# A DLRM tower: ten hot tables instead of nine, layer 3 on VectorE, and the last step's layers by side

### What is the reference?

```python
e = stack([tbl_f[ids[:, f]] for f in range(26)], axis=1)      # 2048 samples, 26 tables of 1000 to 125000 rows x 128
combined = concatenate([dense[:, None, :], e], axis=1)        # (2048, 27, 128)
inter = einsum("bnd,bmd->bnm", combined, combined)[:, TRIU_I, TRIU_J]   # 351 pairs
h = concatenate([dense, inter, dense], axis=1)                # 607 wide
h = maximum(h @ W_top1 + b_top1, 0)                           # 512
h = maximum(h @ W_top2 + b_top2, 0)                           # 256
y = h @ W_top3                                                # (2048, 1), float32
```

### What does the change do?

The tenth smallest table (1250 rows, 10 chunks) becomes hot, so 16 tables are gathered, in four groups of four a side. The dense features come transposed from memory and are copied into `featT` and `denseT` by ScalarE. The places for raw tables go from five to three. Layer 2 is computed per side with the samples as output rows, and bias, ReLU and layer 3 are done by VectorE. In the last step, the layers are computed side by side. TensorE's loop begins at step 1 instead of 2. The diff, cut:

```diff
@@ sizes and order of the banks
-    GROUPS = [range(q, min(q + Q, NC)) for q in range(0, NC, Q)]
+    GROUPS = [range(q, min(q + Q, len(cold))) for q in range(0, len(cold), Q)]
...
     VISITS = [("cold", 0, 0), ("hot", 0, 0), ("cold", 0, 1), ("hot", 0, 1), ("cold", 0, 2), ("hot", 0, 2),
-              ("cold", 0, 3), ("cold", 0, 4), ("cold", 1, 0), ("hot", 0, 3), ("cold", 1, 1), ("hot", 0, 4),
-              ("cold", 1, 2), ("cold", 1, 3), ("cold", 1, 4)]
+              ("cold", 0, 3), ("hot", 0, 3), ("cold", 1, 0), ("hot", 0, 4), ("cold", 1, 1), ("hot", 0, 5),
+              ("cold", 1, 2), ("cold", 1, 3)]
...
-        RAW_PLACES = 5
+        RAW_PLACES = 3
...
-N_HOT = 9
+N_HOT = 10
@@ SyncE
+            def load_dense(i):
+                wait(sp, denseT_ready, i)
+                sp.dma_start(dense_in[:, :], dense[:, i * SB:(i + 1) * SB]).then_inc(dense_loaded, 16)
...
             for i in range(1, STEPS):
-                load_dense(i, 0)
-                load_ids(i, 0)
-                load_ids(i, 1)
-                load_ids(i, 2)
-                load_dense(i, 1)
-                load_ids(i, 3)
-                load_ids(i, 4)
+                load_dense(i)
+                for lot in range(NL):
+                    load_ids(i, lot)
@@ TensorE
             def transpose_pairs(i, side):
                 pe.wait_ge(pairs_ready, i * SIDES + (side + 1))
-                if side == 1:
-                    wait(pe, y_taken, i)
+                if side == 0:
+                    pe.wait_ge(y_ready, i + 1)
...
-            def layer2(i, m):
-                w = slice(m * P, (m + 1) * P)
+            def layer2(i, side):
                 for c in range(M1):
-                    if m == 0 and c % 2 == 0:
+                    if side == 0 and c % 2 == 0:
                         pe.wait_ge(hid1_ready, i * 2 + (c // 2 + 1))
-                    last = nc.tensor.matmul(hidden2_at(m), w2s[:, c, w], hid1[:, c, :],
+                    last = nc.tensor.matmul(hidden2_at(side), hid1[:, c, side * P:(side + 1) * P], w2s[:, c, :],
                                             start=c == 0, stop=c == M1 - 1)
...
-            def layer3(i):
-                pe.wait_ge(hid2_ready, i + 1)
-                for c in range(M2):
-                    last = nc.tensor.matmul(bankH[1][0:1, 0:SB], w3s[:, c:c + 1], hid2[:, c, :],
-                                            start=c == 0, stop=c == M2 - 1)
-                last.then_inc(y_full, 1)
+            def last_pairs(i, side):
+                pe.wait_ge(pairs_ready, i * SIDES + (side + 1))
+                for c in range(C):
+                    last = nc.tensor.transpose(bankT[2 - side][:, c * P:(c + 1) * P],
+                                               pairs[side][:, c * P:(c + 1) * P], ident[:, :])
+                last.then_inc(pairsT_full, 1)
+
+            def last_layer1(i, side):
+                if side == 0:
+                    pe.wait_ge(denseT_ready, i + 1)
+                    pe.wait_ge(y_ready, i + 1)
+                pe.wait_ge(pairsT_ready, i * SIDES + (side + 1))
+                b = slice(side * P, (side + 1) * P)
+                for m in range(M1):
+                    if m > 1:
+                        pe.wait_ge(last_hid1_ready, side * M1 + (m - 1))
+                    o, w = last_hidden1_at(side, m), slice(m * P, (m + 1) * P)
+                    nc.tensor.matmul(o, wd[:, w], denseT[:, b], start=True, stop=False)
+                    for c in range(C):
+                        last = nc.tensor.matmul(o, wp[:, c, w], pairsT[:, c, b], start=False, stop=c == C - 1)
+                    last.then_inc(last_hid1_full, 1)
+
+            def last_layer2(side):
+                for c in range(M1):
+                    pe.wait_ge(last_hid1_ready, side * M1 + (c + 1))
+                    last = nc.tensor.matmul(bankT[side][:, 0:H2], hid1[:, c, side * P:(side + 1) * P], w2s[:, c, :],
+                                            start=c == 0, stop=c == M1 - 1)
+                last.then_inc(last_hid2_full, 1)
@@ TensorE, step
                 if not first:
                     layer1(b, 0)
                     layer1(b, 1)
-                transpose_group(i, 0, 4)
+                hot_lot(i, 3)
                 transpose_group(i, 1, 0)
-                hot_lot(i, 3)
-                transpose_group(i, 1, 1)
                 if not first:
                     layer1(b, 2)
                     layer1(b, 3)
                 hot_lot(i, 4)
+                transpose_group(i, 1, 1)
+                hot_lot(i, 5)
                 transpose_group(i, 1, 2)
-                if first:
-                    products(i, 0)
-                    transpose_group(i, 1, 3)
-                    transpose_group(i, 1, 4)
-                    products(i, 1)
-                    return
+                if not first:
+                    layer2(b, 0)
+                products(i, 0)
                 transpose_group(i, 1, 3)
-                layer2(b, 0)
-                transpose_group(i, 1, 4)
-                products(i, 0)
-                layer2(b, 1)
+                if not first:
+                    layer2(b, 1)
                 products(i, 1)
-                layer3(b)
...
-            step(1)
-            with pe.Fori(2, STEPS) as i:
+            with pe.Fori(1, STEPS) as i:
                 step(i)
             last = STEPS - 1
-            transpose_pairs(last, 0)
-            transpose_pairs(last, 1)
-            for m in range(M1):
-                layer1(last, m)
-            for m in range(M2):
-                layer2(last, m)
-            layer3(last)
+            last_pairs(last, 0)
+            last_layer1(last, 0)
+            last_pairs(last, 1)
+            last_layer2(0)
+            last_layer1(last, 1)
+            last_layer2(1)
@@ ScalarE
+            def place_dense(i):
+                act.wait_ge(dense_loaded, i * 16 + 16)
+                for side in range(SIDES):
+                    nc.scalar.copy(by_sample(side)[:, :, 0], dense_in[:, side * P:(side + 1) * P])
+
             def copy_dense(i):
-                for side in range(SIDES):
-                    k, before = visit(i, "cold", side, 0)
-                    act.wait_ge(bankT_free[k], before + 1)
-                    last = nc.scalar.copy(denseT[:, side * P:(side + 1) * P], by_sample(side)[:, :, 0])
-                last.then_inc(denseT_ready, 1)
+                nc.scalar.copy(denseT[:, :], dense_in[:, :]).then_inc(denseT_ready, 1)
@@ VectorE
+            def results(i):
+                dve.wait_ge(hid2_full, i * SIDES + SIDES)
+                both = bankH[0][:, :].rearrange("p (s h) -> p s h", h=H2)
+                nc.vector.tensor_tensor(both, both, b2s[:, :].unsqueeze(1).broadcast_to([P, SIDES, H2]), ALU.add)\
+                  .then_inc(biased, 1)
+                dve.wait_ge(biased, i + 1)
+                for side in range(SIDES):
+                    last = nc.vector.scalar_tensor_tensor(weighed[:, side, :], hidden2_at(side), 0.0, w3s[:, :],
+                                                          ALU.max, ALU.mult, accum_out=y_col[:, i, side:side + 1])
+                last.then_inc(y_ready, 1)
...
                 if i < STEPS - 1:
                     for n in range(RING):
                         piece(i + 1, n)
-                for side in range(SIDES):
-                    triangle(i, side)
+                triangle(i, 0)
+                if i:
+                    results(i - 1)
+                triangle(i, 1)
                 if i < STEPS - 1:
                     for n in range(RING, NP):
                         piece(i + 1, n)
+            for side in range(SIDES):
+                last_results(STEPS - 1, side)
```

More of the change, by code:

```diff
@@ L35, in dlrm_tower @@
     ACT, ALU = mybir.ActivationFunctionType, mybir.AluOpType
-    B, D = dense.shape
+    D, B = dense.shape
     HOT = len(hot)
@@ L41, in dlrm_tower @@
     H1, H2 = w2.shape[1] * P, w2.shape[2]
-    M1, M2 = H1 // P, H2 // P
+    M1 = H1 // P
     SIDES = 2
@@ L51, in dlrm_tower @@
     Q = 4
-    GROUPS = [range(q, min(q + Q, NC)) for q in range(0, NC, Q)]
+    GROUPS = [range(q, min(q + Q, len(cold))) for q in range(0, len(cold), Q)]
     NG = len(GROUPS)
-    GATHERED = [len([slot for slot in group if slot]) for group in GROUPS]
     R = chunk_rows(hot[0].shape[0])
@@ L116, in dlrm_tower @@
         idx = sb("idx", [P, STEPS * SIDES, NC - 1], int32)
-        rows = [sb(f"rows{s}", [P, NC, D]) for s in range(SIDES)]
+        rows = [sb(f"rows{s}", [P, NC - 1, D]) for s in range(SIDES)]
+        dense_in = sb("dense_in", [P, SB])
         featT = [sb(f"featT{s}", [P, P * N + S]) for s in range(SIDES)]
@@ L129, in dlrm_tower @@
         w2s = sb("w2s", [P, M1, H2])
-        w3s = sb("w3s", [P, M2])
+        w3s = sb("w3s", [P, H2])
         b1s = sb("b1s", [P, M1])
-        b2s = sb("b2s", [P, M2])
-        y_row = sb("y_row", [1, 2, SB])
-        RAW_PLACES = 5
+        b2s = sb("b2s", [P, H2])
+        y_col = sb("y_col", [P, STEPS, SIDES])
```

(117 more changed lines are left out.)

### Where does the old version spend its time?

One profiled execution on the slowest core, in us unless ns is written; L12 is line 12 of the kernel. 1 busy time (PEld: TensorE's weight loads), 2 busy tenths in 40 slices (PEclk: granted clock), 3 DMA queues, 4 the chain that ended last, 5 costly groups with the idle time before them and its releaser, 6 DMA issues.

```text
span 379.7 us, 13389 instructions
## 1 busy us (share of the span) xinstructions
PE 337.3 (89%) x6064; PEld 306.5 (81%) x6064; DVE 212.4 (56%) x229; ACT 164.3 (43%) x258; POOL 262.5 (69%) x280
## 2 busy tenths in 40 slices
PE   0476767999789997999999999999999999999986
PEld 0476756999569995799879997899879997999964
DVE  0889952974129741494438653693449751880110
ACT  2465432564215642255415634455425632464522
POOL 6787777777777777777777777777777777774000
PEclk9998989999969999899999999999999999999999
DMA  7999712431133321333114321333124311111000
GB/s 188 257 254 283 231 53 82 117 104 57 54 88 109 102 57 54 92 104 104 55 49 122 87 90 55 99 96 98 55 72 121 98 55 54 55 49 41 1 2 0
DMA packets 19348, 35.55 MB, mean 94 GB/s; under 512 B 6029, under 2 KB 9237, under 8 KB 19322
## 3 DMA queue, kind: packets, MB, share of 16 engines
q0 software_dynamic: 8704, 17.84, 17.1%
q1 hardware_dynamic: 10618, 17.34, 15.9%
HBM read 35.15 MB, written 0.01 MB: 93 GB/s over the span
## 4 chain that ended last, share of the span: by engine, by line
PE 83%; POOL 7%; issue 6%; DMA 2%; ACT 1%; DVE 0%; DVEq 0%
PE bankT L315 35%; PE gram L341 14%; PE bankH L362 11%; PE bankT L328 8%; PE bankH L371 7%; POOL rows L292 7%; PE bankH L360 4%; PE bankH L379 2%; DMA rows<-in_tbl,idx 2%; PE bankH L351 1%; DMA idx<-in_cold_ids 1%; ACT featT L453 0%; ACT featT L462 0%; DVE arena L588 0%; ACT arena L482 0%
## 5 line engine op out<-in xcount | busy, mean ns | idle before, releaser
L292 POOL DMA_INDIRECT rows<-in_tbl,idx x272 | 261.7, 962 | 84.3 <-issue 82.6
L582 DVE TENSOR_TENSOR onehot<-ids_wide,row_no 125x2048 fp32r<-125x2048 int32 (+1 forms) x72 | 170.2, 2403 | 54.0 <-PE bankT L315 53.2
L315 PE MATMUL bankT<-onehot,table_high 125*128 125x256 f32 x608 | 155.1, 294 | 3.6 <-issue 3.6
L315 PE MATMUL bankT<-onehot,table_low 125*128 125x256 f32 x608 | 150.5, 287 | 0.0
L315 PEld LDWEIGHTS bankT<-onehot,table_high 125*128 125x128 f32 x608 | 119.0, 196 | 4.6 <-issue 4.0
L315 PEld LDWEIGHTS bankT<-onehot,table_low 125*128 125x128 f32 x608 | 119.1, 196 | 0.2
L453 ACT COPY featT<-bankT 128x512 f32<-128x512 f32 (+1 forms) x80 | 87.1, 1163 | 19.5 <-PE bankT L328 17.7
L462 ACT COPY featT<-bankT 128x256 f32<-128x256 f32 (+1 forms) x80 | 43.6, 662 | 81.5 <-PE bankT L315 80.8
L341 PE MATMUL gram<-featT 128*32 128x26 f32 x4096 | 54.2, 196 | 16.2 <-issue 10.2
L341 PEld LDWEIGHTS gram<-featT 128*32 128x32 f32 x4096 | 45.9, 111 | 26.9 <-issue 25.1
L588 DVE STREAM_TRANSPOSE arena<-gram 128x832 f32<-128x832 f32 x16 | 16.8, 1050 | 84.5 <-PE gram L341 80.0
(11 more groups left out here) (20 smaller groups left out, 76.4 us busy)
## 6 DMA issues: line engine op xcount, KB each, us to landing
ids_wide<-in_hot_ids SPq DMA_DIRECT2D x32, 256.0 KB, 3.5
rows<-in_tbl,idx POOLq DMA_INDIRECT x272
arena<-in_tbl SPq DMA_DIRECT2D x7, 448.0 KB
arena<-in_tbl SPq DMA_DIRECT2D x2, 560.0 KB
rows<-in_dense SPq DMA_DIRECT2D x16, 64.0 KB
ids_wide<-in_hot_ids SPq DMA_DIRECT2D x8, 128.0 KB, 3.2
wp<-in_w_pairs SPq DMA_DIRECT2D x1, 768.0 KB, 12.8
w2s<-in_w SPq DMA_DIRECT2D x1, 512.0 KB, 12.8
```

Source lines behind the costliest of these rows:

```text
L292: nc.gpsimd.indirect_dma_start(rows[side][:, slot, :], None, cold[slot - 1][:, :], bass.IndirectOffsetOnAxis(ap=idx[:, i * SIDES + side, s ...
L315: last = nc.tensor.matmul(o, table[h][x][0:R, c, :], onehot[n % RING][0:R, at:at + SB], start=not begun, stop=c == CH[h] - 1 and x == 1, s ...
L582: nc.vector.tensor_tensor(made, given, row_no_of(h0, chunks).broadcast_to(shape), ALU.is_equal)\
```

### What were the times without the change?

| | before |
|---|---|
| median of three runs | 383.29 us |
| the profiled execution's own time | 381.48 us |
| its span in the profile | 379.7 us |
| TensorE (PE) busy | 337.3 us (89%) |
| VectorE (DVE) busy | 212.4 us (56%) |
| ScalarE (ACT) busy | 164.3 us (43%) |
| GpSimd (POOL) busy | 262.5 us (69%) |
| granted TensorE clock, mean | 0.978 |

### What did the forecast say?

TensorE was taken to set the loop's time, with GpSimd's gathers ahead of their use. Steps 1 to 7 +7.4, first pass -4.1, step 0 -3 and tail -3 gave -2.7 us: 380.5 us, range 375 to 387.

### Did it help?

Change in run time: +17.8%.

The changed kernel takes 449.94 us (448.79 to 467.0), against 381.66 us for the kernel before on the same chip: a ratio of 1.178, 95% interval 1.170 to 1.187. It was forecast at 380.5 us. The execution that was profiled took 467.0 us, 17 us above the median, and has a span of 465.2 us; the ratios leave it out, and its rows show where the time is rather than how much of it there is.

What follows compares the result with a forecast made beforehand.

Steps and rivals of the forecast that it cites:

- Step 0 was forecast 3 us shorter: Preparation before the loop: a one-table lot replaces the two-table lot after the awaited gather, and two gathers fewer follow; about -3 us.
- TensorE's wait for the 24th gather: In step 0 of the kernel before, TensorE waited for this gather until 42.5 us, with a two-table lot after it.
- Each step was forecast 0.9 us longer: Loop on TensorE: 20 more hot matmuls +2.4 us, four transposes fewer -0.4, layer 3 gone -1.0; about +0.9 us per step.
- the 2.0 us forecast: Last step, whose part of the path held no layer 3: grows by 2.0 us; steps 1 to 7 together +7.4 us.
- The loop's slow first pass: Step 2, slow from TensorE issue gaps as the first pass, falls to steady length when the loop starts at step 1; -4.1 us.
- The tail: Products' end to run's end, 18 us: side 0's layers stop waiting, layer 3 leaves TensorE, two VectorE operations follow; about -3 us.
- The way to slower that was named: Loop's one-hot ring misses by 1.2 us a step, or three raw places delay weights: 389 us; slower by over 1%, chance 0.15.
- the ring of three one-hot buffers with ten pieces: Next step's first piece waits for the last hot lot; three 2.28 us pieces precede the triangle, just fitting 8 us of TensorE work.
- The weights: Slower case in the loop: three raw places might bring the weights late, giving 389 us.

### Why was the prediction wrong?

The prediction was 380.5 us in a range of 375 to 387; the kernel took 449.9, against 381.7 before. Its sum priced the work that TensorE gains and loses, and held no term for the loading of TensorE's own instructions beyond the first pass, nor for a wait that the new order creates in step 0. These two make 51 of the 68 us.

**The main cause: TensorE's loop is loaded anew while it runs, 38.7 us.** The program of TensorE is loaded in pieces of 256 instructions. The new loop body is 24 instructions longer, and because the loop begins at step 1 instead of 2 it starts 17 instructions ahead of a boundary; it touches eight pieces where the old one touched seven. In the profiled run nine packets of instructions were loaded again behind three of the six turns, and none in the passes between; TensorE stood still at each of these turns for 6 to 7 us and again in the products. With 24 instructions of filler ahead of step 0 the same loop touches seven, and the kernel took 411.3 us instead of 449.9; in the profiled runs the issue waits in the loop fell from 48.6 us to 1.2, instruction packets from 39 to 12 in all. With 12 instructions, too few to cross the boundary, nothing was gained (472.6 us in one profiled run, against 467.0 for the profiled run of the change as made). With 46 instructions ahead of the old kernel, which push its loop over a boundary, that kernel went from 382.2 to 407.6 us. With only the loop's start put back to step 2, the changed kernel took 419.2 us. So it is the place of the loop, not its length alone.

The Trainium skill (Runtime: NRT & Kernel Launch, section Instruction fetch mechanics) says that TensorE's instruction memory holds 128 KiB, 2048 instructions, filled in blocks of 16 KiB or 256 instructions. The trace agrees on the block: the 18 packets of the kernel before are 0.29 MB, and the gaps recur 256 instructions apart. The same section says that a taken branch to a page outside a window of two forces a fetch before execution goes on. Here the measurement decides otherwise: the kernel before branches back over six pieces in each pass, and between 165 and 361 us, with four turns of its loop, its queue moved no packet.

What stays open: why the changed loop, which touches eight pieces, is loaded anew only in every second pass (at the turns at 175, 280 and 387 us, not between), and why the old kernel with 46 instructions was loaded anew only at the turn to step 7. "More than seven touched pieces" fits all eight kernels that were timed as the condition for repeated loading, not as a count of it.

**Step 0 was forecast 3 us shorter and became 16 to 19 us longer** (step 1 began on TensorE at 63.1 us before, at 79.4 in the changed kernel and at 82.2 with the filler). The prediction took TensorE's wait for the 24th gather as what ended step 0. Two other things did.

- 12.4 us: SyncE now loads step 1's dense features ahead of step 1's ids, after ScalarE's dense copy of step 0, which stands at the end of ScalarE's step 0. VectorE, whose program makes three one-hot pieces of step 1 before it frees the gram bank (the memory that the products are written to), waited 15.6 us for those ids, and TensorE 13.7 us for VectorE. With that one copy moved to the beginning (the early copy below), the kernel with the filler went from 411.3 to 398.8 us, and step 1 began 10.9 us earlier. In the old kernel the first ids of step 1 hung on no such copy.
- About 8 us: with the early copy, TensorE still began step 1 at 71.3 us, against 63.1 before. VectorE reached the end of step 0's tables and pieces at 50.6 us instead of 43.7. The tenth table's low part and piece are 1.5 and 2.8 us of these 7; most of the rest is that VectorE waited 13.1 us instead of 10.2 for the high parts that ScalarE makes. Three places instead of five for the hot tables as they come from memory are a likely reason. The split is read from the traces, and no part of it was tried by itself.

**Each step was forecast 0.9 us longer and is 1.3 us longer.** With the loop well placed and the early copy, steps 3 to 6 took 43.1 to 43.3 us against 41.8 to 42.2. This term was nearly right, and step 7, up to its last product, grew by the 2.0 us forecast (38.1 to 40.1).

**The loop's slow first pass was forecast to be saved, 4.1 us.** On the old kernel this edit alone saved 3.4 us, from 381.7 to 378.3. In the changed kernel with the loop well placed and the early copy, steps 1 and 2 together took 96.7 us against 92.6, 4.1 more, of which 2.6 are added work: step 2 fell to 44.9 us, but step 1 took 51.8, with a stop of 4.1 us at the last boundary in the loop. The term was right by itself and was spent again in step 1.

**The tail was forecast 3 us shorter and became 1.3 us shorter.** From the last product to the end it took 16.8 us against 18.1 before. The part that was forecast came: from the last product to the last result computed it took 13.3 us instead of 16.5. But the results now stand in a column of 128 partitions and not in a row, and the last store took 144 packets instead of 2; from its issue to the end of SyncE's wait for it there were 3.1 us instead of 1.1. The prediction had no term for it. First the store of the kernel before and its packets (376 to 380 us), then those of the changed kernel with filler and early copy (392 to 398 us):

```profile
378.13 0.23 SPq L235 DMA_DIRECT2D out_y<-y_row  x1
q1 hardware_dynamic: 2, 0.00, 0.1%
```

```profile
394.02 0.33 SPq L241 DMA_DIRECT2D out_y<-y_col  x1
q1 hardware_dynamic: 144, 0.00, 1.3%
```

This too is read from the traces; the store was not changed by itself.

**The way to slower that was named did not come.** It was the ring of three one-hot buffers with ten pieces, at 389 us. With the loop well placed, TensorE waited 0.6 us for one-hot pieces from 135 to 395 us. The weights were not late either. But the place that it pointed at, three one-hot pieces ahead of the triangle that frees the gram bank, is where step 0 lost its 13.7 us, through late ids and not through the ring.

From the changed kernel with filler and early copy, the rest adds up by the profiles: 8.2 (step 0), 4.1 (steps 1 and 2), 5.0 (steps 3 to 6), 2.0 (step 7), -1.3 (tail), together 18.0 us; the spans are 397.5 and 379.7 us. So even without its two accidents the change was a loss of about 17 us, nearly half of it in step 0. In the loop the tenth hot table's 20 matmuls cost more than the transposes and layer 3 that left TensorE, and the gathers that it saves were not what TensorE waited for: from 165 to 370 us it waited 1.4 us in the kernel before, and for no gather.

### What carries over to other kernels?

When a long loop runs on an engine, count its instructions (waits and register instructions too) and where it starts: compare the instruction queue's packets inside the loop before and after, and read unexplained issue waits at the branch back as loading. A loop that just fits can be pushed out by any edit ahead of it, so time a change twice, once with the loop's start shifted, before its mechanism is blamed. When a load is put first in a queue's order, look up what it waits for in step 0 too, since the preparation has another order than the loop. When a result's layout changes, price its store: the last one stands alone at the end.

### What did the runs show of the hardware?

TensorE ran a loop of 1552 to 1576 instructions without loading it again where it touched seven pieces of 256 (12 or 18 packets of 16 KB in the whole trace), and loaded it again at some of its turns where it touched eight (27 or 39 packets). A stall at such a turn was 6 to 8 us long, and behind the one of 7.1 us the granted clock was at 0.51 for 7 us. The last store of 256 results took 3.1 us from issue to the end of the wait as 144 packets out of 128 partitions, and 1.1 us as 2 packets out of one. The profiled execution of the changed kernel took 467.0 us, and its other three 448.8 to 450.4 us.
